# Timing POOL's products to DVE's maxima, and giving DVE two of eight, in a memory layer

## What was changed

POOL makes six of eight products, and begins them only when DVE has reached a maximum or index run (after the group's one-hots, or after the sum of pairs). DVE makes the other two, with the relu in the same instruction, straight from PSUM; in the last 16 steps they take turns. PE does both inner products and both gather sums of a group ahead of the group's gate products, and ACT both relus ahead of its copies. The difference of the best scores moves behind the index run.

```diff
@@ -58,6 +58,7 @@
 CH = 16
 STEPS_G = 16
 STEPS = STEPS_G * NG
+PICKS, SHARES = 12, 6
 
 
 class Tally:
@@ -354,6 +355,26 @@
 
             return 2 + i % 4 if n == 0 else 4 + i % 2
 
+
+        def by_pool(i):
+
+            return i % 8 not in (4, 5) if i < STEPS - STEPS_G else i % 2 == 0
+
+        def pool_steps(i):
+
+            return sum(by_pool(k) for k in range(i + 1))
+
+        def gated_by(eng, i):
+
+            if by_pool(i):
+                eng.wait_ge(gated_pool, pool_steps(i))
+            else:
+                eng.wait_ge(gated_dve, i + 1 - pool_steps(i))
+
+        def all_gated(eng, m):
+
+            eng.wait_ge(gated_pool, pool_steps(STEPS_G * m + STEPS_G - 1))
+            eng.wait_ge(gated_dve, STEPS_G * (m + 1) - pool_steps(STEPS_G * m + STEPS_G - 1))
 
         @block.sync
         def _(sp):
@@ -513,14 +534,21 @@
                                            ALU.mult).then_inc(scaled_pool, 1)
 
             for i in range(STEPS):
+                if not by_pool(i):
+                    continue
                 m, q = divmod(i, STEPS_G)
-                pool.wait_ge(inner_relu, i + 1)
+                pool.wait_ge(inner_relu, pool_steps(i))
                 if q == 0:
                     pool.wait_ge(ge_out, STEPS_G * (m + 1))
                 if i >= 2:
                     pool.wait_ge(acc_used, i - 1)
+                t, j = divmod(i + STEPS_G, 8)
+                if t < NT - 1 and j in (0, 6):
+                    pool.wait_ge(hot_made, 4 * t + j // 2 + 1)
+                if t < NT - 1 and j == 2:
+                    pool.wait_ge(pick_order, PICKS * (t + 1) + 3)
                 pool.tensor_tensor(gated[:, q % 2], relued[:, q % 2], ge[:, m % 2, 2 * q:2 * q + 2, :], ALU.mult)\
-                    .then_inc(gr_done, 1)
+                    .then_inc(gated_pool, 1)
 
 
         @block.scalar
@@ -667,7 +695,7 @@
 
                 m, x = divmod(t, 2)
                 if x == 0 and j == 0 and y == 0 and m >= 2:
-                    act.wait_ge(gr_done, STEPS_G * (m - 1))
+                    all_gated(act, m - 2)
                 act.wait_ge(g_made, 4 * t + j + 1)
                 at = P * x + HT * y + CH * j
                 act.activation(ge[:, m % 2, :, at:at + CH], g_ps[:, y, :].rearrange("p (c v) -> p v c", c=CH),
@@ -675,9 +703,11 @@
 
             def relu_inner(i):
 
+                if not by_pool(i):
+                    return
                 act.wait_ge(inner_ready, i + 1)
                 if i >= 2:
-                    act.wait_ge(gr_done, i - 1)
+                    gated_by(act, i - 2)
                 act.activation(relued[:, i % 2], in_ps[:, i % 2, :].rearrange("p (i n) -> p i n", i=2), ACT.Relu)\
                     .then_inc(inner_relu, 1)
 
@@ -706,12 +736,11 @@
                     i = 8 * t - STEPS_G + 2 * j
                     if i >= 0:
                         relu_inner(i)
+                        relu_inner(i + 1)
                     if t + 1 < NT and j == 3:
                         put_picks(t + 1)
                     for y in range(2):
                         ge_part(t, j, y)
-                    if i >= 0:
-                        relu_inner(i + 1)
                     if x == 0 and j == 0 and t >= 4:
                         take_out(t // 2 - 2)
                     if t + 1 < NT and j == 1:
@@ -1058,8 +1087,10 @@
             def inner(i):
 
                 m, q = divmod(i, STEPS_G)
-                if i >= 2:
-                    pe.wait_ge(inner_relu, i - 1)
+                if i >= 2 and by_pool(i - 2):
+                    pe.wait_ge(inner_relu, pool_steps(i - 2))
+                elif i >= 2:
+                    gated_by(pe, i - 2)
                 for c in range(2):
                     last = pe.matmul(in_ps[:, q % 2, c * GT:(c + 1) * GT], wdt[:, 2 * q + c, :], xT[:, GT * m:GT * m + GT],
                                      start=True, stop=True)
@@ -1068,7 +1099,7 @@
             def gather_out(i):
 
                 m, q = divmod(i, STEPS_G)
-                pe.wait_ge(gr_done, i + 1)
+                gated_by(pe, i)
                 if q == 0 and m:
                     pe.wait_ge(out_read, m)
                 for c in range(2):
@@ -1102,13 +1133,12 @@
                         inner(i)
                         if i >= 2:
                             gather_out(i - 2)
+                        inner(i + 1)
+                        if i >= 1:
+                            gather_out(i - 1)
                     if t + 1 < NT and j == 3:
                         turn_trip(t + 1)
                     gates(t, j)
-                    if i >= 0:
-                        inner(i + 1)
-                        if i >= 1:
-                            gather_out(i - 1)
                     if t >= 4 and x == 0 and j in (1, 2):
                         turn_out(t - 4 + j - 1)
                     if t + 2 < NT and j == 1:
@@ -1508,13 +1537,13 @@
             def pair_places(t):
 
                 picked(t, 4)
-                dve.tensor_tensor(evd, best, best[:, :, 0:1].broadcast_to([P, NH, TK]), ALU.subtract).then_inc(diff_done, 1)
                 for hh in range(NH):
                     last = dve.max_index(best_at[:, :, hh], best[:, hh, :], sums[:, hh].rearrange("p i j -> p (i j)"))
                 last.then_inc(pick_order, 1)
 
             def pair_sides(t):
 
+                dve.tensor_tensor(evd, best, best[:, :, 0:1].broadcast_to([P, NH, TK]), ALU.subtract).then_inc(diff_done, 1)
                 picked(t, 5)
                 dve.tensor_scalar(side[:, :, 0, :], best_at, 3, None, ALU.logical_shift_right)
                 dve.tensor_scalar(side[:, :, 1, :], best_at, 7, None, ALU.bitwise_and).then_inc(pick_order, 1)
@@ -1607,6 +1636,19 @@
                 dve.tensor_tensor(weigh[:, x], hot_v.unsqueeze(1).broadcast_to([P, PARTS, CH // 2, VL, 2]),
                                   uvw[:, t % 2, j, 2:5, :].rearrange("p w (g c) -> p w g c", c=2)
                                   .unsqueeze(3).broadcast_to([P, PARTS, CH // 2, VL, 2]), ALU.mult).then_inc(hot_made, 1)
+
+            def gate(i):
+
+                if by_pool(i):
+                    return
+                m, q = divmod(i, STEPS_G)
+                dve.wait_ge(inner_ready, i + 1)
+                dve.wait_ge(ge_out, STEPS_G * (m + 1))
+                if i >= 2:
+                    dve.wait_ge(acc_used, i - 1)
+                dve.scalar_tensor_tensor(out=gated[:, q % 2], in0=in_ps[:, q % 2, :].rearrange("p (i n) -> p i n", i=2),
+                                         scalar=0.0, in1=ge[:, m % 2, 2 * q:2 * q + 2, :], op0=ALU.max, op1=ALU.mult)\
+                    .then_inc(gated_dve, 1)
 
             def add_out(t):
 
@@ -1664,12 +1706,20 @@
                         pick_keys(t + 1, 1)
                     if j == 1 and t + 1 < NT:
                         pick_pairs(t + 1)
+                    if i >= 0:
+                        gate(i)
                     if j == 2 and t + 1 < NT:
                         pick_numbers(t + 1)
                     if j == 3 and t + 2 < NT:
                         pick_keys(t + 2, 0)
-            for t in range(NT - 4, NT):
-                add_out(t)
+                    if i >= 0:
+                        gate(i + 1)
+            for i in range(STEPS - STEPS_G, STEPS):
+                gate(i)
+                if i in (STEPS - STEPS_G + 5, STEPS - STEPS_G + 7):
+                    add_out(NT - 4 + (i - STEPS + STEPS_G - 5) // 2)
+            add_out(NT - 2)
+            add_out(NT - 1)
 
 
 def kernel(**inputs):
```

More of the change, by code:

```diff
@@ L267, in build_tower @@
             "zt_staged", "s_ready", "s_picked", "diff_done", "pexp_done", "trip_done", "trip_turned", "uvw_ready"))
-        hot_order, hot_made, g_made, ge_out, inner_ready, inner_relu, gr_done, share_order = (sem(x) for x in (
-            "hot_order", "hot_made", "g_made", "ge_out", "inner_ready", "inner_relu", "gr_done", "share_order"))
+        hot_order, hot_made, g_made, ge_out, inner_ready, inner_relu, gated_pool, gated_dve, share_order = (sem(x) for x in (
+            "hot_order", "hot_made", "g_made", "ge_out", "inner_ready", "inner_relu", "gated_pool", "gated_dve", "share_order"))
         acc_used, out_read, out_turned, h_out = (sem(x) for x in ("acc_used", "out_read", "out_turned", "h_out"))
@@ L1466, in _ @@
             sequence(1, False)
-            PICKS, SHARES = 12, 6
             def picked(t, n):
```

## What the kernel has to compute

```python
def _forward(queries, Wq, bq, keys, w_down, w_up):
    x = queries.reshape(-1, D)
    q = (x @ Wq + bq).reshape(-1, N_HEADS, D_KEYS)
    ...
    s1t, i1 = lax.top_k(s1, TOP_K)
    s2t, i2 = lax.top_k(s2, TOP_K)
    all_scores = (s1t[..., :, None] + s2t[..., None, :]).reshape(-1, N_HEADS, TOP_K * TOP_K)
    all_idx = (i1[..., :, None] * N_KEYS + i2[..., None, :]).reshape(-1, N_HEADS, TOP_K * TOP_K)
    scores, best = lax.top_k(all_scores, TOP_K)
    indices = jnp.take_along_axis(all_idx, best, axis=-1)
    inner = jnp.einsum('bd,bhkd->bhk', x, w_down[indices])
    vals = jax.nn.relu(inner) * jax.nn.softmax(scores, axis=-1)
    return jnp.einsum('bhk,bhkd->bd', vals, w_up[indices])
```

## Where the time went without the edit

| | us |
|---|---|
| time, median of 3 (lowest, highest) | 1299.06 (1298.12, 1302.07) |
| profiled execution, its own time | 1298.0 |
| its span | 1296.3 |
| busy: PE, DVE, ACT, POOL | 1032.7, 1077.0, 565.5, 299.9 |

### Its profile

The page is one execution under the profiler, slowest core; times in us unless marked ns, Lnnn a source line. Parts: engine busy times, 40 slices in busy tenths (PEclk is TensorE's granted clock), DMA queues, the critical chain, the costliest instruction groups (busy, mean ns, idle before and its releaser), DMA issues. The chain is left out here.

```text
span 1296.3 us, 27601 instructions
## 1 busy us (share of the span) xinstructions
PE 1032.7 (80%) x11110; PEld 500.6 (39%) x11110; DVE 1077.0 (83%) x2982; ACT 565.5 (44%) x786; POOL 299.9 (23%) x203
## 2 busy tenths in 40 slices
PE   6607099999999997569888877557999988999898
PEld 3401021212121213321223313235776666776677
DVE  6508099999999992879899887899999999999940
ACT  5300077777777776210244664123333333333333
POOL 7000000000000002000154161003444444444446
PEclk7655599999999999765599888557899999999999
DMA  2565500000000003063000000000000000000000
GB/s 67 89 80 72 51 2 1 2 1 2 2 1 2 2 2 131 9 93 45 2 1 2 3 1 2 1 2 3 2 7 3 6 7 3 6 3 6 5 4 9
DMA packets 17727, 23.64 MB, mean 18 GB/s; under 512 B 5993, under 2 KB 11581, under 8 KB 17344
## 3 DMA queue, kind: packets, MB, share of 16 engines
q1 hardware_dynamic: 16992, 20.83, 9.5%
q0 software_dynamic: 608, 1.06, 0.3%
HBM read 15.81 MB, written 5.77 MB: 17 GB/s over the span
## 5 line engine op out<-in xcount | busy, mean ns | idle before, releaser
L1222 DVE TENSOR_REDUCE mhalf<-ps 128x1 f32<-128x512 f32 x512 | 316.6, 680 | 78.2 <-PE ps L783 78.0
L592 ACT ACTIVATE probs<-ps 128x1024 f32<-128x1024 f32 x256 | 249.8, 1022 | 178.0 <-PE ps L803 178.0
L522 POOL TENSOR_TENSOR probs<-dist,big 128x512 f32<-128x512 f32 x128 | 192.6, 1506 | 316.2 <-PE ps L1075 210.0
L783 PE MATMUL ps<-big 48*128 48x512 bf16 x512 | 180.8, 407 | 93.2 <-DMA big<-k_scr 41.2
L783 PEld LDWEIGHTS ps<-big 48*128 48x128 bf16 x512 | 40.4, 94 | 304.2 <-DVE mhalf L1222 194.1
L1064 PE MATMUL ps<-xT,big 128*128 128x256 f32 x512 | 153.6, 427 | 0.0
L803 PE MATMUL ps<-big 51*128 51x512 bf16 x512 | 140.8, 386 | 3.4 <-ACT probs L592 2.0
L673 ACT ACTIVATE big<-ps 128x512 f32<-128x512 f32 x128 | 69.5, 594 | 162.0 <-PE ps L1054 160.1
L1075 PE MATMUL ps<-probs,big 128*128 128x256 f32 x512 | 139.6, 398 | 0.6 <-POOL probs L522 0.6
L1054 PE MATMUL ps<-splits,vall 64*128 64x32 bf16 x6144 | 88.8, 176 | 63.6 <-DVE splits L1607 63.4
L813 PE MATMUL ps<-probs,big 128*32 128x512 f32 x1024 | 137.1, 608 | 0.7 <-ACT probs L592 0.5
(11 more groups left out here) (204 smaller groups left out, 1314.2 us busy)
## 6 DMA issues: line engine op xcount, KB each, us to landing
big<-k_scr SPq DMA_DIRECT2D x36, 128.0 KB, 7.1
big<-q_scr SPq DMA_DIRECT2D x48, 64.0 KB
big<-L_ffn_w_down_in SPq DMA_DIRECT2D x1, 2048.0 KB, 8.1
big<-L_ffn_w_up_in SPq DMA_DIRECT2D x1, 2048.0 KB, 12.6
q_scr<-splits SPq DMA_DIRECT2D x2, 768.0 KB, 6.3
k_scr<-splits SPq DMA_DIRECT2D x2, 768.0 KB, 14.7
big<-sh SPq DMA_DIRECT2D x96, 2.0 KB
big<-q_scr SPq DMA_DIRECT2D x12, 128.0 KB, 6.4
```

What stands on the lines that cost most here:

```text
L522: pool.tensor_tensor(gated[:, q % 2], relued[:, q % 2], ge[:, m % 2, 2 * q:2 * q + 2, :], ALU.mult)\
L592: act.activation(probs[:, V % 2, 2 * pr:2 * pr + 2, :], score_ps[:, E % 2], ACT.Exp, scale=D0 ** -0.5).then_inc(exp_done, 1)
L783: pe.matmul(ring_slot(ring_no["max", k]), QS[HEADS_AT[par], n, qh, x, qt * P:(qt + 1) * P], KS[HEADS_AT[par], n, x, kh * QC:(kh + 1) * QC] ...
L1222: dve.tensor_reduce(mhalf0[:, u % 2, 8 * par + 4 * x + qt, kh:kh + 1], ring_wait(ring_no["max", k]), X, ALU.max)\
```

## Expected

DVE was taken to set the pace: 22.00 + 1.38 = 23.4 us, with added losses and waits 24.3 us a tile, 316 us for 13, 35 us less. So 1299 - 35 = 1264 us, between 1249 and 1281.

## Timing with the edit

Run time went down by 4.3%.

The changed kernel takes 1244.26 us (median; 1243.25 to 1245.8) against 1299.1 us: a ratio of 0.9574, 95% interval 0.9561 to 0.9586, so 54.8 us less. That is 20 us more gain than forecast, and outside the range that was given.

What follows compares the result with a forecast made beforehand.

Steps and rivals of the forecast that it cites:

- That stretching, not work, made the tiles long: DVE from tile 2 on: some 5 us of each 26.98 us tile is stretching beside POOL's products, most of it removable.
- That maxima and index runs don't suffer beside POOL: DVE's picks: eight maxima take 1.12 us although POOL works through nearly all, so six of eight products move there.
- A product on DVE at 0.69 us: DVE's two products of its own: priced at 0.69 us each, like the sum of their size, 1.38 us a tile.
- The 0.3 us a tile set aside for waits between PE and DVE: Each full tile: 0.3 us added for waits between the two engines, as PE is near the limit.
- A loss of 0.2 us at each of three places: Pick runs: two POOL products need about 2.9 us against about 2.8 us of picks; 0.2 us added at each place.
- The tile before: Kernel before, from tile 2 on: 13 tiles were said to take 350.68 us, 26.98 us each.
- Nothing from the end of the layer: Last tile and 16 steps behind it: paced by PE already, about 4.95 us a group, 1.73 a step; left unchanged.
- The rival, that gather sums ahead of gate products make PE wait in order: On PE: late POOL products delay PE, then one-hots; a 28 us tile, about 1312 us; chance of slower 0.04.
- how close PE is: PE in the 50 us stretch: busy 44.16 us, 23.8 us of each present tile, part at a lower clock.

## Review

### Why the prediction was wrong in size and right in kind

The main cause of the 55 us is that, from tile 2 to tile 14, POOL's products no longer run beside any of DVE's operations but maxima and index runs. In tiles 2 to 13 before, two thirds of the products (64 of 95) started under another operation of DVE, five of DVE's operations a tile were held up by more than 0.4 us, and all together they were stretched by 5.0 us of a tile's 27.35 us (the last of the three one-hot operations from 0.95 to 1.21 us on average, a 128x64 shift from 0.18 to 1.06 us). After, all 72 products started under a maximum or index run, and nothing was stretched. Those 12 tiles went to 23.67 us each, 44.2 us in all. Tile 14 saved another 5.9 us: its stretch went from 5.1 to 0.1 us and DVE's waiting from 2.1 to 0.1 us, against 1.4 us for DVE's own products. In the last tile products still run beside the one-hots, and stretch them.

Three parts of the change bring this about: the start waits (a product waits until DVE has reached a maximum or index run), the order (PE does both inner products and gather sums of a group ahead of its gate products, ACT both relus ahead of its copies) and the division (DVE makes two of eight products).

**That stretching, not work, made the tiles long: right.** Over all eight combinations of the three parts, each run, the tile is 22.0 us of undisturbed work (measured while POOL is idle), plus stretch, plus DVE's waiting, plus DVE's own products, within 0.25 us.

**That maxima and index runs don't suffer beside POOL: right.** Eight maxima took 1.11 us with a product beside them, and each search of an index run 0.25 us, as without POOL.

**A product on DVE at 0.69 us: right.** It took 0.687 us. The 0.3 us a tile set aside for waits between PE and DVE was right as well: DVE's waiting went from 0.2 to 0.5 us.

**A loss of 0.2 us at each of three places, because two products would outlast the picks (the maxima and index runs): wrong.** Two of POOL's products were taken to need 2.9 us with their start, against 2.8 us of picks. They took 2.50 us from start to end and were through 0.08 us before the picks ended, so the 0.6 us a tile never appeared: 7 us over 12 tiles.

**The tile before: misread.** A tile's length in the kernel before was put at 26.98 us, from a row that was taken for the first group of tile 15 and is the fourth group of tile 14. The right length is 27.35 us; the forecast so lost 0.37 us a tile, 4.5 us in all. Together the two slips make the forecast's 2.68 us a tile out of the measured 3.68: 1.0 us a tile, 12 us in all.

**Nothing from the end of the layer: wrong.** Tile 14 was priced like the others at 2.7 us and gave 5.9 us; what follows it was left as it was and gave 3.3 us. From the last group's gate products to the end it is 37.6 us before and 35.3 us after. In the trace one inner product and one gather sum (0.86 us each) now stand ahead of those gates, and the last gather sum no longer waits 0.59 us for POOL. Most of the rest is the group at the start of tile 15, from one group's gate products to the next: 6.64 us at a granted PE clock of 0.74 before, 5.91 us at 1.00 after. These 3.3 us were read from the trace and not tried by a run. Nor was the 1.4 us ahead of tile 2, which in the profiles of the other runs moves by more than that. The 12 us of the full tiles, 3.2 us of tile 14, these 3.3 us and the 1.4 us are the 20 us that the forecast fell short.

**The rival, that gather sums ahead of gate products make PE wait in order: it didn't come.** It is the other way round: with the old order put back into the changed kernel the time rose by 38 us, to 1282.0 us, since about half of POOL's products then ran beside other operations of DVE (1.6 us of stretch a tile), and DVE waited 0.8 us a tile for the inputs of its own. The old order's cost in tiles 2 to 13 is 26 us; 4.4 us lie ahead of tile 2, where the order does not act.

**What the prediction didn't see is that no part carries the gain.** The division alone gave 2.7 us, within what can't be measured, the order alone 12 us, the start waits alone 25 us: 39 us together, where all three give 55. Taken out of the full change one at a time, they cost 6, 38 and 15 us. The waits set where a pair may start, the order sees to it that both inputs are there by then, and the division takes the two products for which no pick run is left. The first reading of these runs, that the order was most of the gain by itself, fell when the order alone left 4.6 us of stretch a tile.

**What it saw only in part is how close PE is.** It had PE near the limit and part of its work at a lower clock. In tiles 2 to 13 PE's busy time went from 291.4 us at a mean granted clock of 0.93 (between its levels of 1.2 and 2.4 GHz) to 277.0 us at 1.00, for the same matmuls; between its pieces of work it waited 36.7 us for one-hots before, and 2.1 us after. The clock isn't the cause of the gain, since before DVE waited no longer than while POOL was idle (0.2 us a tile). But 291.4 us of PE work would not have fitted into the 284.0 us that these tiles now take: at the old clock they would have stopped at about 24.3 us each, an estimate from that busy time that no run tried.

### What to carry to other kernels

When two engines slow each other, compare each operation's time with one from a stretch where the other engine is idle; the sum of the differences is what there is to win, here 5.0 of 27.35 us a tile. Then put the work of the second engine beside operations that don't suffer, and see that its inputs are ready there: a start wait without the order, or the order without the wait, left 3.4 and 4.6 us of it (with all products on the second engine). Find the boundaries of a period by its pattern of gaps and not by counting rows near the end, where the pattern changes.

### What the runs showed of the hardware

The price of an overlap doesn't follow the size of DVE's operation: a shift of 128x64 went from 0.18 to 1.15 us (median) beside a product of 1.3 us, and the sum of 128x512 from 0.69 to 1.75 us. Either side can be the one held: where products started inside DVE's one-hots, POOL's median product took 2.01 us instead of 1.28, and most DVE operations there kept their time.

The Trainium skill's page "SBUF — State Buffer", section "Who interferes with whom", says that a DVE instruction with two SBUF inputs contends with a GpSimd instruction that reads SBUF, that one with at most one SBUF input outside the 2-port modes doesn't, and that whoever issues first makes the other block. The traces agree: the two-input products and sums stretch (0.69 to 1.75 us), maxima, with one input, don't (1.11 us), and both DVE and POOL are seen held. The shift has one input too and is stretched; by that section it would have to run in a 2-port mode, and no run here shows in which mode it ran.
